# Weight-magnitude pieces in the projection stage: two stage buffers become six, and 104 pieces become 112

## What was changed

The array `wv` holds the cast value weights, 128 x 8192 in bf16. After the last group of values (`v_mm` at 16) nothing reads it. The change uses it as four more stage buffers of 128 x 1024 in f32, from piece 24 on. The first 22 pieces are done in steps 0 to 16 over two buffers, as before, and the other 90 (before 82) are spread over steps 17 to 79, over six buffers. The attention block sums eight pieces fewer.

```diff
-NPP, NPA, NPQ = 384, 104, 64
+NPP, NPA, NPQ = 384, 112, 64
-    d_pp, d_ps = sem2("d_pp"), sem2("d_ps")
+    d_pp, d_ps = [sem(f"d_pp{i}") for i in range(6)], sem2("d_ps")
+    NPW = 22
+    HOME = [i % 2 if i < NPW else (i - NPW) % 6 for i in range(NPA)] + [i % 2 for i in range(NPA, NST)]
+    PREV = [max([j for j in range(i) if HOME[j] == HOME[i]], default=-1) for i in range(NST)]
+
+    def stage_home(i):
+        return pp_stg[HOME[i]][:] if HOME[i] < 2 else wv[:, (HOME[i] - 2) * 2048:(HOME[i] - 1) * 2048].bitcast(F32)
+
     def stage_load(eng, i):
-        if i >= 2:
-            eng.wait_ge(pp_red, i - 1)
+        if PREV[i] >= 0:
+            eng.wait_ge(pp_red, PREV[i] + 1)
         src = pp_src(i) if i < NPA else wo_h.ap()[i - NPA] if i < NPA + 32 else pp_src(i - 32)
-        eng.dma_start(out=pp_stg[i % 2][:], in_=src).then_inc(d_pp[i % 2] if i < NPA else d_ps[i % 2], 16)
+        eng.dma_start(out=stage_home(i), in_=src).then_inc(d_pp[HOME[i]] if i < NPA else d_ps[i % 2], 16)
...
             if n == 12:
                 for i in range(24, 28):
                     cast(i)
-            while k < NPA * (n + 1) // 80:
+            if n == 17:
+                scalar.wait_ge(v_mm, 16)
+                for i in range(NPW + 2, NPW + 6):
+                    stage_load(scalar, i)
+            while k < (NPW * (n + 1) // 17 if n < 17 else NPW + (NPA - NPW) * (n - 16) // 63):
                 pp_sum(scalar, k)
-                if k + 2 < NPA:
-                    stage_load(scalar, k + 2)
+                if k in PREV[:NPA]:
+                    stage_load(scalar, PREV.index(k))
                 k += 1
```

More of the change, by code:

```diff
@@ L136, in build @@
     NST = NPP + 32 - NPQ
+    NPW = 22
[3 more added lines that the diff above has]
+        return pp_stg[HOME[i]][:] if HOME[i] < 2 else wv[:, (HOME[i] - 2) * 2048:(HOME[i] - 1) * 2048].bitcast(F32)
     def stage_load(eng, i):
-        if i >= 2:
-            eng.wait_ge(pp_red, i - 1)
+        if PREV[i] >= 0:
+            eng.wait_ge(pp_red, PREV[i] + 1)
         src = pp_src(i) if i < NPA else wo_h.ap()[i - NPA] if i < NPA + 32 else pp_src(i - 32)
-        eng.dma_start(out=pp_stg[i % 2][:], in_=src).then_inc(d_pp[i % 2] if i < NPA else d_ps[i % 2], 16)
+        eng.dma_start(out=stage_home(i), in_=src).then_inc(d_pp[HOME[i]] if i < NPA else d_ps[i % 2], 16)
     def stage_wait(scalar, i):
         if i < NPA:
-            scalar.wait_ge(d_pp[i % 2], 16 * (i // 2 + 1))
+            scalar.wait_ge(d_pp[HOME[i]], 16 * HOME[:i + 1].count(HOME[i]))
         else:
@@ L154, in pp_sum @@
         c = i if i < NPA else i - 32
-        scalar.activation(pp_stg[i % 2][:], pp_stg[i % 2][:], AF.Abs, accum_out=ppart[:, c:c + 1]).then_inc(pp_red, 1)
+        scalar.activation(stage_home(i), stage_home(i), AF.Abs, accum_out=ppart[:, c:c + 1]).then_inc(pp_red, 1)
     ast = contextlib.ExitStack()
```

## The computation

```python
def weight_quant(w):
    scale = 1.0 / jnp.clip(jnp.mean(jnp.abs(w)), 1e-05, None)
    return jnp.clip(jnp.round(w * scale), -1, 1) / scale

q = x @ Wq + bq; k = x @ Wk + bk; v = x @ Wv + bv        # then rotary on q and k
out = softmax(mask(q @ k.T / sqrt(64))) @ v
x = layernorm(x + out @ Wo + bo)
y = bitlinear(silu(bitlinear(x, w_gate)) * bitlinear(x, w_up), w_down)
return layernorm(x + y)
```

## Baseline

| | before |
|---|---|
| time, median of 3 runs (lowest, highest) | 5123.98 us (5021.54, 5134.57) |
| the profiled execution, its own time | 5029.07 us |
| its span (slowest core) | 5027.5 us |
| TensorE / VectorE / ScalarE / GpSimd busy | 4283.1 / 2747.1 / 1890.7 / 1285.1 us |
| granted TensorE clock, mean by core | 0.949 to 0.955 |
| projection matmuls (L236) | 1280, 286.0 us busy |
| idle ahead of them, released by ScalarE's cast (L263) | 25.0 us |
| \|w\| sums of ScalarE (L155) | 320, 336.8 us busy |
| idle ahead of them | 299.3 us, of it 224.3 us for loads of w_gate |

### Profiler output for the unedited kernel

How to read it: one execution, slowest core, us unless ns; L and a number is a source line. 1 busy time by engine, 2 the same in 40 slices (tenths; PEclk the granted TensorE clock), 3 DMA queues, 4 the chain that set the end, 5 groups by cost and what they waited for, 6 DMA issues and landing times.

```text
span 5027.5 us, 67323 instructions; the slowest of 8 cores (4992.7 to 5027.5 us)
## 1 busy us (share of the span) xinstructions
PE 4283.1 (85%) x20340; PEld 1916.4 (38%) x20340; DVE 2747.1 (55%) x4464; ACT 1890.7 (38%) x2503; POOL 1285.1 (26%) x993
## 2 busy tenths in 40 slices
PE   7984677777778887788868899989999989999897
PEld 3431333333333333333323344434444434444343
DVE  3774767777767774788778542234232260322341
ACT  4443637557647774566644521110011100111100
POOL 1442117425506872122210021110021110211100
PEclk9996989999999999899978999999999999999998
DMA  8775454354354444999968952213232222322132
GB/s 280 240 225 172 140 168 134 123 172 127 118 172 130 139 136 160 300 306 312 298 208 267 310 175 76 76 59 109 97 109 76 76 84 84 130 76 78 57 109 84
DMA packets 246319, 778.46 MB, mean 155 GB/s; under 512 B 27969, under 2 KB 79313, under 8 KB 236498
## 3 DMA queue, kind: packets, MB, share of 16 engines
q1 hardware_dynamic: 195058, 593.75, 37.4%
q0 software_dynamic: 35936, 125.87, 6.9%
q10 hardware_dynamic: 14976, 54.53, 3.7%
HBM read 673.37 MB, written 100.66 MB: 154 GB/s over the span
## 4 chain that ended last, share of the span: by engine, by line
PE 38%; DMA 9%; issue 5%; DVE 5%; ACT 1%; POOL 1%; DVEq 0%; SPq 0%; ACTq 0%; POOLq 0%
PE psU L1057 13%; PE psG L1049 13%; PE psD L1093 11%; DMA wgu_tern<-wgu 2%; DMA stg<-w_gate 1%; DMA stg<-w_up 1%; DVE wgu L1219 1%; ACT sgn L1113 1%; DVE wdq L1219 1%; DMA h<-w_down 1%; DMA wd_tern<-wdq 1%; DMA h<-w_up 1%; DMA stg<-w_down 1%; POOL ssum L1163 1%; DVE h L1347 1%
## 5 line engine op out<-in xcount | busy, mean ns | idle before, releaser
L1049 PE MATMUL psG<-xqTb,wgu 128*128 128x512 bf16 x4096 | 943.8, 384 | 90.3 <-DVE gtr L1303 74.3
L1093 PE MATMUL psD<-wdq,h 128*128 128x512 fp8e4 x4096 | 928.4, 387 | 68.1 <-DVE h L1347 41.5
L1057 PE MATMUL psU<-xqTb,wgu 128*128 128x512 bf16 x4096 | 925.7, 379 | 5.9 <-DVE h L1311 5.7
L812 DVE TENSOR_REDUCE mtp<-psA 128x1 f32<-128x512 f32 (+3 forms) x1280 | 738.8, 608 | 262.7 <-PE psA L567 140.9
L1163 POOL TENSOR_TENSOR ssum<-ssum,sqc 128x512 f32<-128x512 f32 x252 | 337.4, 1339 | 1427.3 <-ACT sqc L1121 1426.4
L688 ACT ACTIVATE pT<-psS 128x1024 bf16<-128x1024 f32 (+3 forms) x640 | 563.3, 895 | 231.8 <-PE psS L584 127.2
L1093 PEld LDWEIGHTS psD<-wdq,h 128*128 128x128 bf16 x4096 | 403.6, 99 | 597.2 <-issue 145.4
L1049 PEld LDWEIGHTS psG<-xqTb,wgu 128*128 128x128 fp8e4 x4096 | 401.4, 99 | 600.9 <-issue 140.8
L1057 PEld LDWEIGHTS psU<-xqTb,wgu 128*128 128x128 fp8e4 x4096 | 397.4, 98 | 498.9 <-issue 26.3
L1130 ACT ACTIVATE gtr<-gtr 128x512 f32<-128x512 f32 x256 | 160.8, 628 | 1119.0 <-DVE gtr L1303 1118.9
L1303 DVE TENSOR_TENSOR gtr<-psG,gbc 128x512 f32<-128x512 f32 x256 | 176.3, 689 | 501.3 <-PE psG L1049 500.3
(11 more groups left out here) (170 smaller groups left out, 4553.6 us busy)
## 6 DMA issues: line engine op xcount, KB each, us to landing
wgu<-wgu_tern SPq DMA_DIRECT2D x192, 512.0 KB, 3.2
pp_stg<-w_up SPq DMA_DIRECT2D x128, 512.0 KB, 4.4
pp_stg<-w_gate ACTq DMA_DIRECT2D x104, 512.0 KB, 5.0
wdq<-wd_tern SPq DMA_DIRECT2D x96, 512.0 KB, 3.2
h<-w_down SPq DMA_DIRECT2D x68, 512.0 KB, 10.6
tqm<-w_down POOLq DMA_DIRECT2D x64, 512.0 KB, 4.8
pp_stg<-w_down SPq DMA_DIRECT2D x64, 512.0 KB, 3.6
wgu_tern<-wgu POOLq DMA_DIRECT2D x64, 512.0 KB, 7.4
```

The costliest lines, as they stand in the source:

```text
L812: vector.tensor_reduce(mtp[u % 2][:, col:col + 1], psA[a % 2][:, 0:w], AX.X, OP.max).then_inc(a_ev, 1)
L1049: t = tensor.matmul(psG[i % 2][:], wgu[i % 3][:, kc * 128:(kc + 1) * 128], xqv[:, kc], start=(kc == 0), stop=(kc == 15))
L1057: t = tensor.matmul(psU[i % 2][:], wgu[i % 3][:, D + kc * 128:D + (kc + 1) * 128], xqv[:, kc], start=(kc == 0), stop=(kc == 15))
L1093: t = tensor.matmul(psD[m][:], h2q(ht)[:, m * 128:(m + 1) * 128], wdq[J % 2][:, hh * 512:(hh + 1) * 512], start=(ht == 0), stop=(ht == NFH ...
```

## Expected

The prediction took the round trip of piece loads over two buffers to hold up the projections' end; 40 to 60 us there and 3 us in attention, in all about 50 us off 5029, gave 4978 us, range 4948 to 5090 us.

## On the chip

Faster: a run takes 1.1% less time than it did.

| | before | after |
|---|---|---|
| time, median (lowest, highest), 5 runs each | 5123.98 us (5021.54, 5155.42) | 5022.13 us (4976.18, 5106.11) |
| the profiled execution, its own time | 5029.07 us | 4977.08 us |
| its span (slowest core) | 5027.5 us | 4975.5 us |
| projection matmuls idle ahead, released by ScalarE's cast | 25.0 us | 7.0 us |

The kernel became faster: the ratio of after to before is 0.9891, 95% interval 0.9864 to 0.9918. The medians also hold executions in which one die ran at a lower clock; the ratio leaves those out, so it is the ratio that the explanation has to meet. It is 1.09% of 5029 us, 55 us, with an interval of 41 to 68 us.

What follows compares the result with a forecast made beforehand.

Steps and rivals of the forecast that it cites:

- the round trip of a load: Projections: with two stage buffers ScalarE waits 167.7 us for piece transfers, making a tail of some 50 us that ends the stage.
- TensorE's waits for casts: Projections: TensorE waited 18.2 us for casts of query weights behind the pieces; without these waits it is done near 380 us.
- The end of the stage: Projections: the stage ends at 390 to 410 us in place of about 450, 40 to 60 us off, all on the path.
- What ends it: Projections: with six buffers the stage ends when the bytes are through or TensorE is done.
- The estimate by bytes: Projections: 59 MB from 200 us on take 190 us at 312 GB/s or 207 us at 285 GB/s.
- The attention stage: Attention: eight pieces fewer at 1.056 us take 8 us off ScalarE, of which 3 us are counted.
- The rival on the other side: Projections: six queued piece loads crowd out query-weight loads and spills, TensorE waits as long as it gains; 5040 us, no chance given.
- the base: Whole kernel: the gain was taken off the profiled execution's 5029 us, giving 4978 us.
- The 50 us of gain: Whole kernel: 40 to 60 us off in the projections and 3 us in attention, in all about 50 us.

## Afterwards

### Why the prediction was right about what held the stage up and about the gain, and wrong in its base and in what ends the stage

**The cause.** The kernel became 55 us faster (ratio 0.9891, interval 0.9864 to 0.9918) because the loads of the |w| pieces got more buffers, so that more of them are in flight. With all else of the change kept but only two buffers, the kernel was slower than before: ratio 1.0063 (1.0019 to 1.0107), with the attention block's first psO matmul at 508.1 us, where it is at 427.2 us with six buffers and was at 476.7 us before. With three buffers it came at 449.5 us and the ratio was 0.9909. (psO is the attention's weighted sum of values; its first matmul marks how early the attention block got going. All stage times here are medians of the eight cores of one execution.)

**Why the stage ended late before.** The prediction said that the round trip of a load over two buffers made a tail of about 50 us after TensorE's last projection matmul, and that neither ScalarE's work nor the DMA engines did. That was right. Before, ScalarE's last sum ended at 448.1 us and the next block began 0.2 us behind it. With six buffers ScalarE's wait for pieces from 100 to 420 us fell from 167.7 to 77.7 us, its work per piece stayed at 1.06 us, the DMA share between 200 and 300 us rose from 0.77 to 0.99, and its last sum ended at 375.6 us. The Trainium skill says in the section "Optimization Strategy" of "Perfetto Trace Analysis" that the same gap repeating over a stretch can mean that there is too little buffer space for the next tile. The trace agrees: with two buffers and 112 pieces, 14 of the last 18 sums had a gap of 1.4 to 2.4 us ahead of them, in which ScalarE waited for the load.

**TensorE's waits for casts.** The prediction counted 18 us of them as delay and put TensorE's end near 380 us without them. TensorE's last projection matmul came at 375.3 us, 19.0 us earlier than before.

**The end of the stage.** The prediction said 390 to 410 us in place of about 450. Measured were 397.8 in place of 448.4 us, 50.6 us less, inside its 40 to 60 us.

**What ends it: this step failed.** The prediction let the stage end when the bytes are through or when TensorE is done, and put the bytes at 390 to 407 us. Neither ends it. ScalarE had summed its last piece at 375.6 us: the slowest core moved 56 MB at 321 GB/s between 200 and 375 us, where the prediction had 59 MB at 285 to 312 GB/s (the 285 stands in none of its rows). What ends the stage is VectorE's rotary chain, which the prediction did not look at. Its last steps of the 64 query tiles lie 229.5 us apart, first to last, on each of the eight cores, 3.64 us a tile, and with three buffers it is the same; before they lay 237.9 to 243.8 us apart, as TensorE came late. TensorE needs only about 3.44 us a tile (465 matmuls in 100 us, 16 to a tile), so at the end four finished tiles, as many as there are PSUM buffers, wait for VectorE. VectorE was through at 389.7 us, and the next block began at 397.8 us. With six buffers and only 104 pieces, 4.2 MB less, the first psO matmul was not earlier (429.5 us). With 128 pieces ScalarE was through at 411.9 us, 19 us behind VectorE, and then the loads and sums did end the stage, at 412.2 us. The estimate by bytes gave the right range because VectorE's end happens to lie inside it, which is luck.

**The last 8 us are open.** On every core the next block began 8.1 to 8.2 us after VectorE's last step where that came last, but 0.2 to 0.3 us after ScalarE's last sum where that did. GpSimd stores the last tile in between and waits for it: on the slowest core it issued the store 0.5 us after VectorE's end, and the store landed 2.0 us later. The other 5.6 us no row accounts for.

**The attention stage.** The prediction gave 3 us to the eight pieces that it loses. It was 4.5 us shorter: 1540.1 for 1544.6 us from the first psO to the first psG matmul (the first of the feed-forward part). But the cores of one execution differ by more, 1531 to 1552 us before, and with six buffers and 128 pieces in the projections it took 1542.9 us, with 104 1543.2 us. So the number of pieces there makes no difference that these runs resolve. Moving 112 in place of 104 pieces into the projections gained nothing measurable either: 0.9891 against 0.9886 with 104. With two buffers it costs: with 112 pieces the ratio was 1.0063 to the kernel before, which has 104.

**The rival on the other side.** The prediction's strongest case against itself said that the queued pieces would crowd out the query weights and spills, so that the time would be 5040 us. The crowding is there: a piece loaded into the old value weights takes 11.3 us to land in the middle case, where a piece took 5.0 us before, and a 1 MB load of query weights takes 10.5 us in place of 7.1 us (middle case from 150 us on). It cost TensorE nothing that shows, since its waits for casts of weights fell from 25.0 to 7.0 us, and none of them is left after 100 us.

**The numbers: the base failed.** The 50 us of gain were right (measured 55 us, interval 41 to 68). What failed in the number is the base: they were taken off the profiled execution's 5029 us, though the median of before was 5124 us. The point of 4978 us thus promised 146 us, or 2.8%, against that median, where the ratio brings 55 us, and it did not fit the prediction's own chance of 0.96 for a change within 2%. The median of after was 5022 us, 44 us above the point and inside the range of 4948 to 5090 us, which had been widened because the median might fall high again. A gain should have been given off the median, or as a ratio: 0.990, for 0.9891 measured.

### What to carry to other kernels

Where one engine both waits for transfers and issues them in program order, see whether its gaps are transfers in flight: if the DMA engines are not full while each sum waits for its load, more buffers help. Here the third one brought 58.6 of the 80.9 us that lay between two and six by the first psO matmul, and by the ratios to before 1.5 of 1.7 percent. An array whose last reader is done in mid-stage is such a buffer for free. Then look for the engine that ends next after the one that is relieved, even if it is not the busiest. Here it is VectorE, which is through 14 us behind TensorE and keeps its 3.64 us a tile whether there are three buffers or six. Once it ends the stage, moving more pieces forward gains nothing that the ratios resolve (104, 112 and 128 pieces: 0.9886, 0.9891 and 0.9902).

### What the runs showed of the hardware

A deeper queue of loads stretched each load, and yet more bytes came through: the pieces in the old value weights landed 11.3 us after their issue in the middle case (5.0 us before), and the core moved 326 GB/s in place of 243 between 200 and 300 us. With three buffers a piece took about 6 us to land, and the core moved 271 GB/s. "DMA: Bandwidth & Descriptors" in the Trainium skill, in its section "Specifications", puts the HBM's share of one core at about 358 GB/s. In the window from 200 to 300 us, with all eight cores at work, the highest mean of a core stayed below it, at 329 GB/s.
